# A recurrent block on one core: convolutions of a sequence spread over all four steps, new order of work in a step

## What was changed

`PLAN` is rewritten. The products of a sequence's convolution begin in the last slot of the sequence two back (x 0 and x 1 in slots 3 and 7), and are spread over four slots; the number of convolutions in slots 0 to 7 goes from 2, 2, 2, 0, 2, 3, 1, 0 to 1, 2, 1, 2, 1, 2, 1, 2, and that of all products from 2, 3, 3, 2, 3, 3, 2, 2 to 3, 3, 2, 3, 2, 2, 2, 3. TensorE does the first product of a `PLAN` entry's second list ahead of `project` rather than behind it. VectorE does the whole of `q_end`, `q_scale` and `q_start` at the start of slots 0 and 4; it does `low_part` ahead of the state update, the scan ahead of `low_output`, and the last convolution ahead of `add_out`. ScalarE does one mask ahead of `high_part` and `silu_conv` at the end of the slot. GpSimd does its weight pieces ahead of the state's decay, the first sums ahead of `ve`, and all sums ahead of `x_parts`.

```diff
-PLAN = [([("x", 0)], [("x", 1)]), ([("x", 2), ("g", 3)], [("x", 3)]), ([("x", 4), ("x", 5)], [("g", 4)]),
-        ([("g", 5)], [("g", 6)]), ([("g", 7), ("x", 0)], [("x", 1)]), ([("x", 2), ("x", 3)], [("x", 4)]),
-        ([("x", 5)], [("g", 0)]), ([("g", 1)], [("g", 2)])]
+PLAN = [([("x", 2), ("g", 2)], [("g", 3)]), ([("x", 3), ("g", 4)], [("x", 4)]), ([("x", 5)], [("g", 5)]),
+        ([("x", 0), ("g", 6)], [("x", 1)]), ([("x", 2)], [("g", 7)]), ([("x", 3)], [("x", 4)]),
+        ([("x", 5)], [("g", 0)]), ([("x", 0), ("g", 1)], [("x", 1)])]
+PLAN_FIRST = ([("x", 0), ("x", 1)], [("x", 2), ("g", 3)])
...
+        def conv_for(q, it, s):
+            b = s // 4
+            return (q + 2, it + 1, b) if s % 4 == 3 else (q + 1, it + b, 1 - b)
...
             def slot(hf, g, s, kind):          # GpSimd
+                for i in split_at(s, kind):
+                    low_piece(it, i)
                 if c in (1, 2):
...
-                for i in split_at(s, kind):
-                    low_piece(it, i)
+                q_adds(it, s, 0)
                 plain_wait(pool, half_ok, 1, sq_done, u + 2)
...
-                q_adds(it, s, 0)
+                q_adds(it, s, 1)
                 if has_next(s, kind):
                     x_parts(u + 1, it + (s + 1) // SLOTS, (s + 1) % SLOTS)
-                q_adds(it, s, 1)
...
                 mid, end = plan(s, kind)       # VectorE
+                if c == 0:
+                    if kind != "first":
+                        q_end(2 * it + s // 4 - 1)
+                    q_scale(it, s)
+                if c == 0:
+                    q_start(it, s)
                 if c > 0:
...
                 dve.tensor_tensor(y[:, r, :], p_yi[:], xd[:, r, :], ALU.add).then_inc(y_done, 1)
+                if kind != "first":
+                    low_part(u - 1)
                 if c == 0:
...
-                if kind != "first":
-                    low_part(u - 1)
+                if not (kind == "last" and s >= SLOTS - 2):
+                    scan(u + 2, it + (s + 2) // SLOTS, (s + 2) % SLOTS, u + 1)
                 if s == 1:
                     low_output(it, (2, 3))
-                if c == 0:
-                    if kind != "first":
-                        q_end(2 * it + s // 4 - 1)
-                    q_scale(it, s)
-                if not (kind == "last" and s >= SLOTS - 2):
-                    scan(u + 2, it + (s + 2) // SLOTS, (s + 2) % SLOTS, u + 1)
...
+                for what, j in end:
+                    if what == "x":
+                        qx, _, bx = conv_for(q, it, s)
+                        conv(qx, j, bx)
                 if kind != "first":
...
                     add_out(u - 1, (s - 1) % SLOTS)
                 if s == 0:
                     low_output(it, (0, 1))
-                if c == 0:
-                    q_start(it, s)
-                for what, j in end:
-                    if what == "x":
-                        conv(q + 1, j, 1 - b)
...
+                q_masks(it, s, 0, 0)           # ScalarE
                 if kind != "first":
                     high_part(u - 1)
+                q_masks(it, s, 0, 1)
+                if s == 1:
+                    high_output(it, (2, 3))
+                if c == 0:
+                    q_masks(it, s, 1, 0)
                 act.wait_ge(y_done, u + 2)
...
-                q_masks(it, s, 0, 0)
                 extra(mid[:1])
-                q_masks(it, s, 0, 1)
+                if c > 0:
+                    q_masks(it, s, 1, 0)
                 extra(mid[1:])
                 if has_next(s, kind):
                     tokens(u + 1, (s + 1) % SLOTS, u)
-                if ("x", XBC - 1) in mid:
-                    silu_conv(q + 1, 1 - b)
+                q_masks(it, s, 1, 1)
+                extra(end)
                 if s == 0:
                     act.wait_ge(d_done, u + 1)
                     high_output(it, (0, 1))
-                if c > 0:
-                    q_masks(it, s, 1, 0)
-                extra(end)
-                if c == 0:
-                    q_masks(it, s, 1, 0)
-                q_masks(it, s, 1, 1)
+                if ("x", XBC - 1) in mid:
+                    silu_conv(q + 1, 1 - b)
...
-                extra(mid)                     # TensorE
+                extra(mid[:1])
+                extra(mid[1:])
                 if has_next(s, kind):
                     turn_in(u + 1, hf * HQ + g * GQ + (s + 1) // 4, (s + 1) % SLOTS, u)
+                extra(end[:1])
                 if kind != "first":
...
                     project(u - 1, it - (1 if s == 0 else 0))
-                extra(end)
+                extra(end[1:])
```

More of the change, by code:

```diff
@@ L489, in plan @@
         def plan(s, kind):
-            return [[w for w in part if not (kind == "last" and (s >= 5 or (s == 4 and w[0] == "x")))] for part in PLAN[s]]
+            if kind == "first":
+                return PLAN_FIRST
+            return [[w for w in part if not (kind == "last" and s >= (3 if w[0] == "x" else 5))] for part in PLAN[s]]
+        def conv_for(q, it, s):
+            b = s // 4
+            return (q + 2, it + 1, b) if s % 4 == 3 else (q + 1, it + b, 1 - b)
         def gates_before(it, s, w):
@@ L595, in slot @@
                         piece(it, i, ow_dram[g, :, i, :])
-                if kind == "switch" and s in (2, 5):
-                    sp.wait_ge(g_done, GU * it + (4 if s == 2 else 8) + 1)
-                    sp.wait_ge(in_done, XBC * (GQ * it + (1 if s == 2 else 2)) + 1)
+                if kind == "switch" and s in (1, 5):
+                    sp.wait_ge(g_done, GU * it + (4 if s == 1 else 8) + 1)
+                    sp.wait_ge(in_done, XBC * (GQ * it + (1 if s == 1 else 2)) + 1)
                     load_xn(hn, s // 4)
@@ L862, in high_output, with evac @@
                     act.activation(ow[:, 0, i, :], raw[:, i % 2, 0:DM], ACT.Copy, scale=raw[:, i % 2, DM:DM + 1]).then_inc(w_hi, 1)
-            def evac(q, j, b, free):
+            def evac(q, j, b, done, count):
                 act.wait_ge(in_done, XBC * q + j + 2)
-                act.wait_ge(b_done, free + 1)
+                act.wait_ge(done, count)
                 act.activation(cv[:, b, j, :], p_in[j % 2][:], ACT.Identity, bias=cp[:, j, 4:5], scale=cp[:, j, 3:4])\
@@ L918, in prologue @@
                 for j in range(XBC):
-                    evac(0, j, 0, 0)
+                    evac(0, j, 0, b_done, 1)
                     if XBC + j < WP:
@@ L935, in extra @@
                         if what == "x":
-                            if s == 4:
+                            if s == 3:
                                 act.wait_ge(cp_ld, 16 * it + 32)
-                            evac(q + 1, j, 1 - b, u)
+                            qx, _, bx = conv_for(q, it, s)
+                            if c == 3:
+                                evac(qx, j, bx, a_done, u + 2)
+                            else:
+                                evac(qx, j, bx, b_done, u + 1)
                         else:
                             silu_gate(gates_before(it, s, j), j)
-                if s == 1:
-                    high_output(it, (2, 3))
                 for i in split_at(s, kind):
@@ L1041, in extra @@
                         if what == "x":
-                            conv_in(q + 1, it + b, j, 1 - b, 3 * (XBC * (q + 1) + j - 1))
+                            qx, ix, bx = conv_for(q, it, s)
+                            conv_in(qx, ix, j, bx, 3 * (XBC * qx + j - 1))
                         else:
                             gate(gates_before(it, s, j), it + (1 if s >= 6 else 0), j)
[L1046 to L1049, removed]
+                if kind == "first":
+                    pe.wait_ge(xn_ld[1], 16 * 4)
+                if kind == "switch" and s % 4 == 3:
+                    pe.wait_ge(xn_ld[b], 16 * 4 * (hf + 2))
                 if c > 0:
```

## The program it belongs to

```python
proj = jnp.einsum('bld,pd->blp', hidden_states, in_proj_w)
gate, hbc, dt = ...                      # 4096, 4096 + 2 * 1024, 64 columns
for k in range(4):                       # causal convolution along the sequence
    conv = conv + pad[:, k:k + L, :] * conv_weight[:, k]
x, Bm, Cm = split(silu(conv))
# per head: state = state * exp(dt A) + dt x B^T;  y_t = state C_t   (over the 512 tokens)
y = y + x * D
yn = y * rsqrt(mean(y^2 over the group of 512 columns) + eps) * norm_weight * silu(gate)
out = yn @ out_proj_w.T
...
idx = jnp.searchsorted(bounds, w / absmax); dq = NF4_CODE[idx] * absmax     # for w1, w2, w3
```

## Baseline

| | before |
|---|---|
| median of 3 runs | 2831.85 us (2829.43 to 2834.56) |
| profiled execution, own time | 2834.62 us |
| its span | 2832.0 us |
| TensorE busy | 2573.0 us (91%) |
| VectorE busy | 2073.1 us (73%) |
| ScalarE busy | 1420.4 us (50%) |
| GpSimd busy | 1633.3 us (58%) |
| granted TensorE clock, mean | 0.973 of full speed |

### Its profile

How to read it: one execution, slowest core, us unless ns; L and a number is a source line. 1 busy time by engine, 2 the same in 40 slices (tenths; PEclk the granted TensorE clock), 3 DMA queues, 4 the chain that set the end, 5 groups by cost and what they waited for, 6 DMA issues and landing times. The chain is left out here.

```text
span 2832.0 us, 42142 instructions
## 1 busy us (share of the span) xinstructions
PE 2573.0 (91%) x12424; PEld 2047.4 (72%) x12424; DVE 2073.1 (73%) x2639; ACT 1420.4 (50%) x2411; POOL 1633.3 (58%) x1311
## 2 busy tenths in 40 slices
PE   6479999999999999999999999999977999999997
PEld 5257777777777777777777777777765888877775
DVE  5468888989889898888989888898972353453423
ACT  2236665666665666666566666666662221231211
POOL 1148787787878788787787878778770000150000
PEclk9889999999999999999999999999998999999999
DMA  5444433333443345454334444433325313232311
GB/s 182 129 92 74 78 73 87 64 83 74 66 80 74 83 74 144 92 67 81 75 82 72 72 74 67 84 75 83 60 51 155 106 61 105 92 93 97 87 45 53
DMA packets 276144, 239.55 MB, mean 85 GB/s; under 512 B 24592, under 2 KB 215184, under 8 KB 275872
## 3 DMA queue, kind: packets, MB, share of 16 engines
q1 hardware_dynamic: 274352, 232.97, 37.6%
q0 software_dynamic: 1712, 5.56, 0.6%
HBM read 196.67 MB, written 41.81 MB: 84 GB/s over the span
## 5 line engine op out<-in xcount | busy, mean ns | idle before, releaser
L653 POOL TENSOR_TENSOR m_q_acc<-m_q_acc,m_q_mask 128x576 f32<-128x576 f32 x448 | 685.7, 1531 | 322.0 <-ACT m_q_mask L906 272.7
L60 PE MATMUL m_p_in<-m_xn,m_wx 128*128 128x512 f32 x2304 | 565.2, 397 | 49.1 <-DVE m_cv L705 25.3
L60 PEld LDWEIGHTS m_p_in<-m_xn,m_wx 128*128 128x128 f32 x2304 | 428.5, 189 | 145.2 <-DVE m_cv L705 28.6
L705 DVE SCALAR_TENSOR_TENSOR m_cv<-m_p_in,m_cp,m_cv 128x511 f32<-128x511 f32 (+2 forms) x576 | 425.1, 742 | 46.2 <-ACT m_cv L868 32.7
L60 PE MATMUL m_p_ou<-m_ow,m_yt 128*128 128x512 f32 x1536 | 409.9, 418 | 9.6 <-DVE m_yt L733 6.2
L60 PE MATMUL m_p_gate<-m_wg,m_xn 128*128 128x512 f32 x1536 | 377.5, 395 | 6.1 <-ACT m_sg L880 6.1
L901 ACT ACTIVATE m_q_mask<-m_q_w 128x576 f32<-128x576 f32 x448 | 302.5, 675 | 135.2 <-POOL m_q_acc L653 75.0
L60 PEld LDWEIGHTS m_p_ou<-m_ow,m_yt 128*128 128x128 f32 x1536 | 294.5, 199 | 75.7 <-issue 7.6
L714 DVE TENSOR_TENSOR_SCAN m_dec<-m_dab,m_eye 128x1024 f32<-128x1024 f32 x128 | 339.2, 2650 | 0.0
L60 PEld LDWEIGHTS m_p_gate<-m_wg,m_xn 128*128 128x128 f32 x1536 | 286.2, 189 | 69.1 <-ACT m_sg L880 10.3
L906 ACT ACTIVATE m_q_mask<-m_q_mask 128x576 f32<-128x576 f32 x448 | 307.1, 685 | 14.2
(11 more groups left out here) (193 smaller groups left out, 3875.5 us busy)
## 6 DMA issues: line engine op xcount, KB each, us to landing
m_dab<-dat SPq DMA_DIRECT2D x128, 512.0 KB, 14.6
m_raw<-in_wx_dram SPq DMA_DIRECT2D x90, 256.0 KB, 5.3
m_raw<-in_ow_dram SPq DMA_DIRECT2D x64, 256.5 KB, 8.1
t_xn<-xnt SPq DMA_DIRECT2D x32, 512.0 KB, 6.6
m_raw<-in_wg_dram SPq DMA_DIRECT2D x62, 256.0 KB, 3.5
m_q_w<-in_w_dram SPq DMA_DIRECT2D x32, 288.0 KB, 6.4
dq<-m_q_res SPq DMA_DIRECT2D x32, 288.0 KB, 5.9
xnt<-n_xh SPq DMA_DIRECT2D x16, 512.0 KB, 2.9
```

The lines of the kernel that those rows point to most:

```text
L60: last = pe.matmul(out, stat(a, k), mov(b, k), start=(n == 0), stop=(n == 3 * kt - 1))
L653: pool.tensor_tensor(q_acc[:], q_acc[:], q_mask[:, j % 2, :, :], ALU.subtract).then_inc(q_add, 1)
L705: dve.scalar_tensor_tensor(out=cv[:, b, j, d:SEQ], in0=p_in[j % 2][:, 0:SEQ - d], scalar=cp[:, j, 3 - d:4 - d], in1=cv[:, b, j, d:SEQ], op ...
```

## Expected

TensorE was taken to bound the state-space stage (about 1,960 of 2,832 us), its work unchanged. Half of about 95 us of its waiting for VectorE, about 47 us, was to go: 2,785 us, range 2,735 to 2,840 us.

## Timing with the edit

| | before | after |
|---|---|---|
| median | 2832.05 us | 2856.77 us (2855.05 to 2856.91, 4 runs) |
| profiled execution, own time; span | 2834.62; 2832.0 us | 2856.91; 2855.1 us |
| TensorE busy | 2573.0 us (91%) | 2590.1 us (91%) |
| VectorE busy | 2073.1 us (73%) | 2129.4 us (75%) |
| GpSimd busy | 1633.3 us (58%) | 1653.9 us (58%) |

What follows compares the result with a forecast made beforehand.

Steps and rivals of the forecast that it cites:

- 54.2 us of TensorE's waiting ahead of turn_in: TensorE, 350 to 1900 us: turn_in reuses the PSUM tile low_part reads, so read as waiting for a late VectorE.
- 20.9 us for an input product's buffer: TensorE, 350 to 1900 us: wait before an input product whose PSUM buffer VectorE's convolution taps still held.
- its work is uneven: VectorE's slots before: slot 0 two convolutions and NF4 work, slot 5 three, slots 3 and 7 none; after, one or two each.
- half of this would stay a gain: State-space stage: half of the 95 us of TensorE's waiting for VectorE comes back, about 47 us.
- The sum: State-space stage: work unchanged, only TensorE's idling to win; 75 us in 1,550, about 95 us over the stage, half won.
- the strongest way to the other side: Slots' NF4 work ahead of y, GpSimd's sums ahead of x_parts: 2831.85 - 40 + 86, about 2,878 us; chance of slower 0.19.

## Afterwards

### Why the prediction was wrong

I forecast 2,785 us (2,735 to 2,840), 47 us less, and the kernel took 2,856.8 us, 24.7 us more.

**Right: which waits would go.** I had read 54.2 us of TensorE's waiting ahead of turn_in (it turns the next slot's inputs) and 20.9 us for an input product's buffer, 350 to 1900 us of the span, as waiting for a VectorE that is late because its work is uneven. After the change these are 0.2 us and nothing, and slot 1 fell from 20.1 to 15.8 us with the same three products. Whether evenness did it, or that VectorE now does low_part (which frees turn_in's buffer) earlier in its slot, no run separates.

**Wrong: that half of this would stay a gain.** The sum took half of the waits (95 us over the stage) off the time, 47 us, and put nothing in their place. But TensorE's idle time in those 1550 us did not fall: 94.7 us before, 98.9 us after, now almost all for add_out (VectorE's adding of a slot's projected output to the sum, 53.2 us), the decay products (VectorE's too, 26.8 us) and high_part (ScalarE's copy of the turned output, 18.7 us). I counted only VectorE's evenness and did not ask what else the new plan wants sooner.

**The main cause of the slowdown is a small load behind a large one.** The new plan begins the convolutions of a sequence in slot 3, one slot sooner; their coefficients, 15 KB, are loaded in that slot behind a 512 KB load and land 12.7 us after their issue (9.7 us before the change, when nothing stood for them). ScalarE stood 49.7 us for them, VectorE 30.5 us for ScalarE, TensorE 26.8 us for VectorE. With nothing changed but this load issued ahead of the large one it landed after 1.8 us and the kernel took 2826.75 us, 7.1 us less than the kernel before beside it: some 32 us better than the change, more than the whole slowdown of 24.7 us.

**The second is an order on VectorE that I did not price.** The change puts the last convolution of a slot, 2.2 us, ahead of add_out, whose PSUM tile TensorE's next state update needs; that update waited 53.2 us in the changed kernel. With add_out put first again, beside the load ahead, the kernel took 2808.17 us, 22.5 us below the kernel before: another 15 us. Here the wait mostly moved (turn_in's rose from 24.1 to 77.6 us): over the whole span TensorE's idle time stayed (250.8 and 250.2 us), its busy time for the same 12,424 instructions fell from 2579.5 to 2558.7 us, and its mean granted clock was 0.971 instead of 0.964. The two moves together are 47 of the 72 us between forecast and measurement.

**The clock was missing from the sum.** I took TensorE's work as the same length before and after. The same instructions kept it busy 2573.0 us before and 2590.1 us after, 17.1 of the 23.1 us by which the span grew, and the mean granted clock fell from 0.973 to 0.958. In slot 4 of one group the clock fell from 2.4 to 1.2 GHz behind a wait of 2.03 us for the decay products and stayed there through a wait of 2.24 us for add_out and 4 us more, in which TensorE did 9 instructions where it then did 21 in 3.8 us; before the change one wait of 2.0 us in slot 1 of that group went with about half as long at the lower clock. The mean clock does not tell the whole of the busy time: with the load ahead and add_out first, TensorE was busy 14.3 us less than in the kernel before, at 0.971 against 0.973.

**A load at the switch of halves is the second thing wanted sooner.** Four 512 KB loads of activations moved one slot ahead, in front of input weights; ScalarE stood 13.8 us for these once and TensorE 9.0 us behind it. Of the stage's 16 groups the two at the switch of halves took 260.5 us together instead of 249.1 us, and 259.4 us with the coefficients' load ahead. No run put this load back alone, so what it costs in the time is read from the trace only.

**What I named as the strongest way to the other side was not it.** I had priced the NF4 work (the rounding of the next stage's weights) ahead of y in slots 0 and 4, and GpSimd's sums ahead of its inputs of the next slot, at 86 us, 2.7 us in each of 32 slots. TensorE hardly shows it: in slot 0 it waits 0.04 us in the mean, and the slot's 3.0 us more go with one product more (2.9 us); slot 4's waits are those for the decay products and add_out above. No run put these orders back alone. GpSimd's new order may act on VectorE: the scaling of y, 1074 ns before, took 1466 ns. Before the change it took 0.75 us where GpSimd did nothing beside it (38 of 101 times) and 1.27 us where GpSimd ran; after the change GpSimd ran beside it every time. That is 0.39 us in each slot of a nearly full engine. Its price in time was not tried alone.

**Not the cause:** project (the product by the output weights) in the last place of a slot. With it alone put back in front of the slot's last products, the kernel took 2931.8 us, 73 us worse than the change.

**Left unpriced:** ScalarE's wait for late input weights (80.3 us between 350 and 1900 us). With the splitting of these weights moved behind high_part, and on GpSimd behind the state's decay, the kernel took 2987.9 us: the wait fell to 6.6 us, but a new one of 142.5 us came up on VectorE, so the run says nothing of the price of the old one.

**Open:** the last 25 us of the 72. VectorE is busy 93% of the stretch from 350 to 1900 us in the fastest kernel (coefficients' load ahead, add_out first), and there the two groups at the switch still take 258.0 us, 8.9 us more than before the change, while the 12 other groups between the first and the last take 29.8 us less (1,439.8 against 1,469.6 us). Putting the loads of slot 1 in another order (large weights ahead of step sizes and activations), beside the coefficients' load ahead, took ScalarE's wait for the input weights from 97.2 to 10.9 us and moved the time by nothing (ratio 0.9979 after 0.9974); it then stood 42.5 us for the output weights.

### What to carry to other kernels

When work is moved to an earlier place, list what it needs besides the engine that is to be relieved, small loads above all, and look what stands ahead of each in its queue: a view of issue-to-landing times shows it before the change is made. A wait that goes is not time won: compare the limiting engine's idle sum and its busy time for the same work, and the granted clock beside them, not the wait that one aimed at. On an engine with little to spare (VectorE was busy 88 to 93% here), try the operation that frees another engine's buffer first; here it was worth 15 us.

### What the runs showed of the hardware

- A load of 15 KB issued behind a load of 512 KB on the same issuing engine (2.2 us behind it in the group shown) landed 12.7 us after its issue, with 14.7 us for the large one (medians); issued ahead of it, after 1.8 us. The Trainium skill, "DMA: Bandwidth & Descriptors", section "Queues, rings and completion order", says that each DMA engine consumes the descriptors of a ring in order; the trace agrees, 12.7 against 1.8 us.
- VectorE's scaling of y, with two operands in SBUF, took 0.75 us alone and 1.27 us (kernel before) to 1.59 us (fastest kernel) on average while GpSimd ran. The Trainium skill, "SBUF — State Buffer", section "Who interferes with whom", says that a VectorE instruction with two SBUF inputs contends with a GpSimd instruction that reads SBUF; the trace agrees, 1466 against 750 ns. A convolution's tap, which reads one operand from PSUM, took 742 and 743 ns.
- In the group shown, the granted clock went from 2.4 to 1.2 GHz behind one wait of 2.00 us (before) or 2.03 us (after). With a second wait of 2.24 us behind the first it stayed there about twice as long. With 94.7 us of idle time in 1550 us the kernel before had a mean of 0.99, the changed one with 98.9 us 0.96.
